# Attention scores on four row groups of TensorE in one set per chunk of heads, and one tanh over four PSUM banks

## The chip, the cores and the metric

The kernel runs on one core of one Trainium2 chip. The metric is the device time of one execution in microseconds (us); the number to be forecast is the median over several executions.

## What is computed

One Flamingo layer with a gate on each half: cross-attention of 8 sequences of 256 tokens (width 256) to 120 keys each, then a mixture of 8 experts of which each token takes 2.

```python
x = x + tanh(g_xattn) * xattn(layernorm(x), ctx, ctx, mask, W_out, scale, log_C)
x = x + tanh(g_ffn) * ffn(layernorm(x), W_gate, W_in, b_in, W_out, b_out)

# xattn, 16 heads of 16 columns
u = einsum('hbqd,hbkd->hbqk', q, k) * scale / sqrt(16)
attn = softmax(where(mask, -inf, tanh(u) * exp(log_C)))
out = concat_heads(einsum('hbqk,hbkd->hbqd', attn, v)) @ W_out.T
```

The change is in the first line of xattn and in its tanh.

## The kernel before, in words

**Stages.** The attention stage handles the 8 batches (b = 0 to 7) in a software pipeline; then come routing (tokens are scattered to rows by expert) and an expert loop that fills the rest of the span. The pipeline's steps b = 0 to 9 are written out by hand: each engine has its own `step(b)` with a fixed order, and semaphores join them. In step b work of four batches is in flight: the queries of b + 1, scores and softmax of b, output projection and second norm of b - 1, gating and routing of b - 2.

**Scores.** The width of 256 is held as two chunks of 128 partitions (`DC` = 2), each with 8 heads. Within a chunk the partitions are four row groups of 32 rows (`RG` = 4, `ROWS` = 32) with two heads each (`PH` = 2); the keys are laid out with zeros so that a product over 32 rows gives one head. Each product is made of three parts (high by high, high by low, low by high: `PARTS`), since operands are split for precision. `scores(b, g)` (line 878) makes one of four groups g of 4 heads with 12 matmuls: 2 heads x 3 parts x 2 row groups, with 32 rows against 256 columns each (line 890). Groups 0 and 2 use row groups 0 and 1 and PSUM banks 0 and 1; groups 1 and 3 use row groups 2 and 3 and banks 2 and 3. So there are two pairs of banks, and a group waits for the tanh two groups earlier:

```python
if b * NG + g >= 2:
    pe.wait_ge(tanh_done, b * NG + g - 1)
```

**Softmax.** On ScalarE, `bounded(b, g)` (line 444) takes tanh of a group's two banks to `probs` (120 x 1024), and `weigh(b, half)` (line 454) takes exp of two groups at once (120 x 2048) in place. `values` (lines 908 and 917) makes the sums and the weighted values of one chunk from it.

**Order by hand around the change.** TensorE's step b: `turn_queries(b+1)` (transposes, line 865), `scores(b,2)`, `spread(b-1)` (928), `gate(b-2)` (960), `scores(b,3)`, `project(b-1)` (938), `values(b,0)`, `rank(b-2)` (971, 972), `scores(b+1,0)`, `scores(b+1,1)`, `turn_xn2(b-1)` (865), `values(b,1)`. In the last batch's step `values(b,1)` stands ahead of `turn_xn2`. ScalarE's step b: `bounded(b,0)`, `bounded(b,1)`, `queries(b+1)` (429), `keep_values(b-1)` (437), `weigh(b,0)`, `bounded(b,2)`, `choice(b-2)` (462), `bounded(b,3)`, `weigh(b,1)`, `xn2_turned(b-1)` (468); DMAs of expert weights are issued from the same engine between some steps (lines 497 and 498 after step 1, 505 and 506 after step 5). VectorE's step b: `invert(b-1)` (575), `split_keys(b+1)`, `low_query(b+1)` (568), `attend(b-1)` (581; waits for `spread`), `choose(b-2)` (607 to 625; waits for `gate`), `norm1(b+2)` (551; steps 0 to 5), `first_weights(b)` (in steps 3 to 7: 663, 666, 670, 670, 675; a first expert's weights are split into parts), `residual(b-1)` (587; waits for `project`) with the second norm's statistics, `slots(b-2)` (waits for `rank`), `norm2(b-1)` (597; waits for GpSimd's `rstd`, 324), whose result `turn_xn2(b-1)` transposes.

Of the kernel before, what the change touches and what calls it, by code (L numbers as in the profile page):

```python
# [6 lines left out]
def flamingo_layer(nc, x, keys_dram, vals_dram, mask_cols, scalars, wo_t, w_gate, w_in, b_in,  # L7
# [12 lines left out]
    B, S, D = x.shape  # L20
    NK = vals_dram.shape[1]
    H = 16
    DH = D // H
    DC = D // P
# [12 lines left out]
    ROWS = 32  # L37
    RG = P // ROWS
    PH = ROWS // DH
    SUMS = DC * PH * ST  # L40
    GH = 4
    AT_START = 18
    IN_GAP = 7
    BEHIND = 3
    NG = H // GH

    SLOT = 256
    SS = SLOT // P
# [11 lines left out]
    with ExitStack() as stack:  # L60
# [351 lines left out]
        @block.scalar  # L412
        def _(act):
            act.dma_start(scal[:, :], scalars.partition_broadcast(P)).then_inc(scal_in, 16)
            act.dma_start(mask_u8[:, :], mask_cols).then_inc(mask_in, 16)
            act.wait_ge(scal_in, 16)
            act.activation(scal2[:, 2:4], scal[:, 2:4], ACT.Tanh).then_inc(scal_done, 1)
            act.activation(scal2[:, 0:1], scal[:, 0:1], ACT.Copy, scale=float(DH) ** -0.5
                           ).then_inc(scal_done, 1)
            act.activation(scal2[:, 1:2], scal[:, 1:2], ACT.Exp).then_inc(c_done, 1)  # L420
            act.wait_ge(scal_done, 2)
            act.wait_ge(c_done, 1)

            def queries(b):

                act.wait_ge(tq_done, b + 1)
                if b >= 2:
                    act.wait_ge(sc_done, (b - 1) * NG)
                act.activation(q_t[b % 2][:, 0, :, :], TQ.rearrange("p (c q) -> p c q", c=DC), ACT.Copy
                               ).then_inc(q_high, 1)  # L430

            def keep_values(b):

                act.wait_ge(av_done, 2 * b + 2)
                if b >= 1:
                    act.wait_ge(proj_done, b)
                act.activation(att_t[:, :, :], AV.rearrange("p (c q) -> p c q", c=DC), ACT.Copy).then_inc(av_kept, 1)

            def bounded(b, g):

                if g == 0 and b >= 2:
                    act.wait_ge(av_done, 2 * (b - 1))
                act.wait_ge(sc_done, b * NG + (g + 1))
                act.activation(probs[:, b % 2, g * GH:(g + 1) * GH, :],  # L444
                               SC[0:NK, 2 * (g % 2):2 * (g % 2) + 2, :].rearrange("k r (h q) -> k (r h) q", q=S),
                               ACT.Tanh, scale=scal2[0:NK, 0:1]).then_inc(tanh_done, 1)

            def weigh(b, half):

                if b == 0 and half == 0:  # L450
                    act.wait_ge(shift_done, 3)
                act.wait_ge(tanh_done, b * NG + (2 * half + 2))
                both = probs[:, b % 2, 2 * half * GH:(2 * half + 2) * GH, :]
                act.activation(both, both, ACT.Exp, bias=key_bias[:, b:b + 1], scale=scal2[0:NK, 1:2]  # L454
                               ).then_inc(exp_done, 1)

            def choice(b):

                act.wait_ge(gap_done, b + 1)
                if b >= 1:  # L460
                    act.wait_ge(pay_done, b)
                act.activation(egap[:, :], gap[:, :], ACT.Exp).then_inc(egap_done, 1)

            def xn2_turned(b):
                act.wait_ge(t2_done, b + 1)
                if b >= 1:
                    act.wait_ge(gate_done, b)
                act.activation(xn2_t[:, :, :], TQ.rearrange("p (c q) -> p c q", c=DC), ACT.Copy
                               ).then_inc(xn2_t_done, 1)

            def step(b):
                if b < B:
                    bounded(b, 0)
                    bounded(b, 1)
                if b + 1 < B:
                    queries(b + 1)
                if 0 <= b - 1 < B - 1:
                    keep_values(b - 1)
                if b < B:
                    weigh(b, 0)  # L480
                    bounded(b, 2)
                if 0 <= b - 2:
                    choice(b - 2)
                if b < B:
                    bounded(b, 3)
                    weigh(b, 1)
                if b == B - 1:
                    keep_values(b)
                if 0 <= b - 1 < B:
                    xn2_turned(b - 1)  # L490

            act.dma_start(wo_sb[:, :, :], wo_t.rearrange("(c p) f -> p c f", p=P)).then_inc(wo_in, 16)
            act.dma_start(wg_sb[:, :, :], w_gate.rearrange("(c p) e -> p c e", p=P)).then_inc(wg_in, 16)
            queries(0)
            step(0)
            step(1)
            act.dma_start(b_in_sb[:, :, :], b_in).then_inc(bias_in, 16)
            act.dma_start(w_in_raw[0][:, :, :], w_in_view[0]).then_inc(w_in_in[0], 16)
            step(2)
            act.dma_start(w_out_raw[0][:, :, :], w_out_view[0]).then_inc(w_out_in[0], 16)  # L500
            step(3)
            act.dma_start(b_out_sb[:, :, :], b_out.partition_broadcast(P)).then_inc(bias_in, 16)
            step(4)
            step(5)
            act.dma_start(w_in_raw[1][:, :, :], w_in_view[1]).then_inc(w_in_in[1], 16)
            act.dma_start(w_out_raw[1][:, :, :], w_out_view[1]).then_inc(w_out_in[1], 16)
            for b in range(6, B + 2):
                step(b)

            def expert(e, i):  # L510
                first = act.value_load(plan[0:1, bass.ds(e, 1)], min_val=0, max_val=MAXT)
                end = act.value_load(plan[0:1, bass.ds(e + E, 1)], min_val=1, max_val=MAXT)
                act.wait_ge(b_in_done, e + 1)
                with act.Fori(first, end) as t:
                    for m in range(0, FC, 2):
                        act.wait_ge(h_done, t * HP + (m // 2 + 1))
                        for out, done in ((hid_parts[:, 0], gelu_high), (hid, gelu_full)):
                            for k in range(2):
                                ins = act.activation(out[:, m + k, :], HB[m // 2][:, k * SLOT:(k + 1) * SLOT],  # L519
                                                     ACT.Gelu, bias=b_in_now[i][:, m + k:m + k + 1])  # L520
                            ins.then_inc(done, 1)

            act.wait_ge(plan_done, 1)
            act.activation(warm[:, :], scal2[:, 0:1], ACT.Gelu)
            with act.Fori(0, NPAIR) as i:
                expert(2 * i, 0)
                expert(2 * i + 1, 1)
        @block.vector
        def _(dve):
# [25 lines left out]
            def split_keys(b):  # L555

                if b >= 2:
                    dve.wait_ge(sc_done, (b - 1) * NG)
                dve.wait_ge(keys_in[b], 16)
                dve.tensor_copy(keys[b % 2][:, 0, :, :], keys_raw[:, b, :, :]).then_inc(khi_done, 1)  # L560
                dve.wait_ge(khi_done, b + 1)
# [298 lines left out]
        def _(pe):  # L860
# [14 lines left out]
                    pe.wait_ge(q_low, b)  # L875
                turn(TQ, xn).then_inc(tq_done, 1)

            def scores(b, g):

                if g == 0:  # L880
                    pe.wait_ge(klo_done, b + 1)
                    pe.wait_ge(q_low, b + 1)
                if b * NG + g >= 2:
                    pe.wait_ge(tanh_done, b * NG + g - 1)
                k, q, c = keys[b % 2], q_t[b % 2], g // 2
                for p in range(PH):
                    for k_part, q_part in PARTS:
                        for r in range(2):
                            rows = slice((2 * (g % 2) + r) * ROWS, (2 * (g % 2) + r + 1) * ROWS)
                            ins = pe.matmul(SC[0:NK, 2 * (g % 2) + r, p * S:(p + 1) * S],  # L890
                                            k[rows, k_part, c * PH + p, :], q[rows, q_part, c, :],
                                            start=((k_part, q_part) == PARTS[0]), stop=((k_part, q_part) == PARTS[-1]))
                ins.then_inc(sc_done, 1)
# [55 lines left out]
            def gate(b):  # L949
                pe.wait_ge(xn2_t_done, b + 1)  # L950
                if b == LATE:
                    pe.wait_ge(tanh_done, B * NG)
                if b < LATE:
                    pe.wait_ge(x2_done, b + 1)
                    if b >= 1:
# [18 lines left out]
            def step(b):  # L974
# [1 line left out]
                if b + 1 < B:  # L976
                    turn_queries(b + 1)
                if b < B:
                    scores(b, 2)
                if 0 <= b - 1 < B:  # L980
                    spread(b - 1)
                if 0 <= b - 2:
                    gate(b - 2)
                if b < B:
                    scores(b, 3)
                if 0 <= b - 1 < B:
                    project(b - 1)
                if b < B:
# [2 lines left out]
                    rank(b - 2)  # L991
                if b + 1 < B:
                    scores(b + 1, 0)
                    scores(b + 1, 1)
                if b == B - 1:
                    values(b, 1)
                if 0 <= b - 1 < B:
# [10 lines left out]
            keep_busy(AT_START)  # L1008
            turn_queries(0)
            scores(0, 0)  # L1010
            scores(0, 1)
            step(0)
            pe.wait_ge(wo_in, 16)
            step(1)
# [102 lines left out]
```

## Time and profile before

| | us |
|---|---|
| executions | 382.72, 382.64, 380.70 (median 382.64) |
| profiled execution, own time | 380.24 |
| its span | 378.5 |
| first and last score matmul group begin at | 11.02, 101.45 |
| first expert matmul begins at | 138.92 |

The span is the time from the first to the last instruction that the profile shows; the profiled execution took 1.7 us more than it. Times in rows are from the span's start. "Busy" is the time in which an engine has an instruction in flight; matmuls overlap one another, so a row's length is not its pace. In the timeline a row is a run of equal instructions: start, length, engine, line, what is written from what, count, and in brackets the idle time before it with what ended it. The chain that ended last is followed back from the last instruction, at each step to what released it.

### The profile page before, as it was taken

The numbers are of one execution on the slowest core, as the hardware profiler recorded it, in microseconds if no ns is written. First come the engines' busy times: TensorE is split into PE (matmuls) and PEld (weight loads), VectorE is DVE, ScalarE is ACT, GpSimd is POOL, SyncE is SP. The second block draws the span as 40 slices with busy tenths as digits, with TensorE's granted clock in tenths as the row PEclk, the third lists the DMA queues.
The fourth block names the chain that finished last, engine by engine and source line by source line (L and its number), as shares of the span: only waits on it lengthen the run. The fifth ranks groups of instructions, "written<-read, shape, count | busy, mean of one in ns | idle before, by whom it ended". The sixth has DMA issues, their size and how long they took to land.

```text
span 378.5 us, 9720 instructions
## 1 busy us (share of the span) xinstructions
PE 338.8 (90%) x3384; PEld 315.0 (83%) x3385; DVE 271.0 (72%) x713; ACT 195.4 (52%) x391; POOL 130.8 (35%) x169
## 2 busy tenths in 40 slices
PE   7799999999983189999999999999999999999990
PEld 7676777677763179999999999999999999999990
DVE  3746787878574228879887879879798888885560
ACT  2787787669731115653356434653366524663340
POOL 2512346543556500443133322433134421333213
PEclk9799999999997569999999999999999999999996
DMA  6998254218112227333829538375228522332122
GB/s 180 302 280 255 83 195 169 72 44 299 66 65 84 106 71 237 56 53 101 239 28 240 114 77 240 52 207 140 43 28 244 110 44 31 73 56 47 38 26 28
DMA packets 35028, 45.63 MB, mean 121 GB/s; under 512 B 3135, under 2 KB 30783, under 8 KB 34879
## 3 DMA queue, kind: packets, MB, share of 16 engines
q1 hardware_dynamic: 24184, 30.30, 27.5%
q0 software_dynamic: 7088, 9.51, 14.1%
q10 hardware_dynamic: 3735, 5.55, 4.8%
q8 instruction: 13, 0.21, 0.2%
q14 instruction: 8, 0.07, 0.1%
HBM read 29.49 MB, written 15.86 MB: 120 GB/s over the span
## 4 chain that ended last, share of the span: by engine, by line
PE 77%; DVE 11%; issue 4%; DMA 3%; POOL 2%; ACT 1%; SPq 0%; POOLq 0%; DVEq 0%
PE bank L1035 29%; PE bank L1048 19%; PE bank L1054 9%; PE bank L865 5%; PE bank L890 3%; PE bank L908 3%; PE bank L917 3%; PE bank L928 2%; PE bank L938 2%; PE bank L960 2%; DVE bn L535 2%; DVE pay L597 1%; DMA x_all<-x 1%; DVE x_all L587 1%; POOL rstd L324 1%
## 5 line engine op out<-in xcount | busy, mean ns | idle before, releaser
L519 ACT ACTIVATE hid_parts<-bank,b_in_now 128x256 fp32r<-128x256 f32 x152 | 66.5, 510 | 124.8 <-PE bank L1035 124.8
L399 POOL DMA_INDIRECT out<-y_sb,dest_i x38 | 69.9, 1840 | 172.5 <-DVE y_sb L843 166.7
L1035 PE MATMUL bank<-xs_t,w_in_sb 128*128 128x256 f32 x912 | 112.2, 282 | 3.3 <-issue 3.0
L1035 PEld LDWEIGHTS bank<-xs_t,w_in_sb 128*128 128x128 f32 x912 | 109.4, 189 | 4.9 <-issue 4.4
L1048 PE MATMUL bank<-w_out_sb,hid_parts 128*128 128x256 f32 x608 | 76.7, 284 | 0.0
L1048 PEld LDWEIGHTS bank<-w_out_sb,hid_parts 128*128 128x128 f32 x608 | 73.3, 189 | 0.0
L519 ACT ACTIVATE hid<-bank,b_in_now 128x256 f32<-128x256 f32 x152 | 67.1, 523 | 0.0
L814 DVE TENSOR_TENSOR hid_parts<-hid,hid_parts 128x512 fp32r<-128x512 f32 x76 | 51.9, 685 | 10.9 <-ACT hid L519 10.7
L1054 PE MATMUL bank<-w_out_sb,hid_parts 128*128 128x256 f32 x304 | 39.0, 281 | 0.0
L1054 PEld LDWEIGHTS bank<-w_out_sb,hid_parts 128*128 128x128 f32 x304 | 37.4, 188 | 0.0
L444 ACT ACTIVATE probs<-bank,scal 120x1024 f32<-120x1024 f32 x32 | 34.6, 1123 | 3.6 <-PE bank L890 2.8
L339 POOL DMA_INDIRECT slot_rows<-pay,slot_i x32 | 32.4, 1014 | 10.2 <-issue 7.0
L454 ACT ACTIVATE probs<-probs,key_bias,scal 120x2048 f32<-120x2048 f32 x16 | 33.7, 2104 | 0.3
L783 DVE CAST xs_t<-bank 128x512 fp32r<-128x512 f32 x20 | 13.8, 691 | 26.1 <-PE bank L865 26.1
L890 PE MATMUL bank<-q_t,keys 32*120 32x256 f32 x384 | 26.7, 300 | 2.0 <-DVE q_t L568 2.0
L890 PEld LDWEIGHTS bank<-q_t,keys 32*120 32x120 f32 x384 | 21.8, 184 | 5.4 <-issue 4.2
L322 POOL TENSOR_SCALAR ve<-mv 128x2 f32<-128x2 f32 x16 | 3.7, 231 | 56.4 <-DVE mv L539 56.3
L693 DVE TENSOR_TENSOR w_in_sb<-w_in_raw,w_in_sb x17 | 20.8, 1225 | 2.6 <-DVE w_in_sb L688 1.7
L703 DVE TENSOR_TENSOR w_out_sb<-w_out_raw,w_out_sb x17 | 20.7, 1217 | 0.0
L1005 PE MATMUL bank<-ident 128*128 128x128 f32 x56 | 11.4, 390 | 10.1 <-DMA slot_rows<-pay,slot_i 8.4
L1005 PEld LDWEIGHTS bank<-ident 128*128 128x128 f32 x56 | 10.9, 299 | 9.8 <-issue 8.5
L843 DVE SCALAR_TENSOR_TENSOR y_sb<-bank,wgt,b_wgt 128x256 f32<-128x256 f32 x38 | 16.8, 479 | 3.1 <-PE bank L1054 2.2
(119 smaller groups left out, 377.9 us busy)
## 6 DMA issues: line engine op xcount, KB each, us to landing
w_in_raw<-w_in SPq DMA_DIRECT2D x6, 1024.0 KB, 5.8
w_out_raw<-w_out SPq DMA_DIRECT2D x6, 1024.0 KB, 9.6
xs<-slot_rows SPq DMA_DIRECT2D x20, 260.0 KB
slot_rows<-pad SPq DMA_DIRECT2D x16, 260.0 KB, 9.0
out<-x_all SPq DMA_DIRECT2D x8, 256.0 KB, 2.4
w_in_raw<-w_in ACTq DMA_DIRECT2D x2, 1024.0 KB, 6.6
w_out_raw<-w_out ACTq DMA_DIRECT2D x2, 1024.0 KB, 8.3
keys_raw<-keys_dram SPq DMA_DIRECT2D x8, 240.0 KB, 10.7
```

Of the source, the lines that this page charges most:

```text
L339: pool.indirect_dma_start(out=slots_dram, out_offset=bass.IndirectOffsetOnAxis(ap=slot_i[b % 2][:, k, s:s + 1], axis=0), in_=pay[b % 2][:, ...
L399: pool.indirect_dma_start(out=out, out_offset=bass.IndirectOffsetOnAxis(ap=dest_i[:, s:s + 1], axis=0), in_=y_sb[:, s, :], in_offset=None, ...
L444: act.activation(probs[:, b % 2, g * GH:(g + 1) * GH, :], SC[0:NK, 2 * (g % 2):2 * (g % 2) + 2, :].rearrange("k r (h q) -> k (r h) q", q=S ...
L454: act.activation(both, both, ACT.Exp, bias=key_bias[:, b:b + 1], scale=scal2[0:NK, 1:2]).then_inc(exp_done, 1)
L519: ins = act.activation(out[:, m + k, :], HB[m // 2][:, k * SLOT:(k + 1) * SLOT], ACT.Gelu, bias=b_in_now[i][:, m + k:m + k + 1])
L693: dve.tensor_tensor(low, raw, high, ALU.subtract)
L814: dve.tensor_tensor(hid_parts[:, 1, 2 * m:2 * m + 2, :], hid[:, 2 * m:2 * m + 2, :], hid_parts[:, 0, 2 * m:2 * m + 2, :], ALU.subtract).th ...
L890: ins = pe.matmul(SC[0:NK, 2 * (g % 2) + r, p * S:(p + 1) * S], k[rows, k_part, c * PH + p, :], q[rows, q_part, c, :], start=((k_part, q_p ...
L1005: pe.matmul(AT[:, 0:P], ident[:, :], ident[:, :], start=True, stop=True)
L1035: ins = pe.matmul(HB[m // 2][:, (m % 2) * SLOT:(m % 2 + 1) * SLOT], w_in_sb[i][:, w_part, c, m * P:(m + 1) * P], xs_t[:, x_part, c, :], st ...
L1048: pe.matmul(YB[s][:, 0:D], hid_parts[:, 0, m, s * P:(s + 1) * P], w_out_sb[i][:, w_part, m, :], start=(m == 0 and w_part == 0), stop=False)
L1054: ins = pe.matmul(YB[s][:, 0:D], hid_parts[:, 1, m, s * P:(s + 1) * P], w_out_sb[i][:, 0, m, :], start=False, stop=(m == FC - 1))
```

## The change

The scores of a whole chunk (8 heads) are made in one set: 24 matmuls, 2 heads x 3 parts x 4 row groups, into all four banks. One tanh of 120 x 2048 then reads the four banks. There are two sets per batch in place of four groups, and a set waits for the tanh of the set just before it. In the orders by hand `scores(b,1)` takes the place of `scores(b,2)`, and the place of `scores(b,3)`, between `gate` and `project`, is empty; `scores(b+1,0)` takes the place of the pair `scores(b+1,0)`, `scores(b+1,1)`. On ScalarE `bounded(b,0)` takes the place of the first two, `bounded(b,1)` that of `bounded(b,2)`, so `choice(b-2)` comes after the whole second tanh. The counts in the other waits on scores and tanh are adapted (`NG` = 4 per batch becomes `DC` = 2).

```diff
-            def bounded(b, g):
+            def bounded(b, c):
...
-                act.wait_ge(sc_done, b * NG + (g + 1))
-                act.activation(probs[:, b % 2, g * GH:(g + 1) * GH, :],
-                               SC[0:NK, 2 * (g % 2):2 * (g % 2) + 2, :].rearrange("k r (h q) -> k (r h) q", q=S),
+                act.wait_ge(sc_done, b * DC + (c + 1))
+                act.activation(probs[:, b % 2, c * CH:(c + 1) * CH, :],
+                               SC[0:NK, :, :].rearrange("k r (h q) -> k (r h) q", q=S),
                                ACT.Tanh, scale=scal2[0:NK, 0:1]).then_inc(tanh_done, 1)
...
                 if b < B:
                     bounded(b, 0)
-                    bounded(b, 1)
...
                     weigh(b, 0)
-                    bounded(b, 2)
+                    bounded(b, 1)
                 if 0 <= b - 2:
                     choice(b - 2)
                 if b < B:
-                    bounded(b, 3)
                     weigh(b, 1)
...
-            def scores(b, g):
+            def scores(b, c):
...
-                if b * NG + g >= 2:
-                    pe.wait_ge(tanh_done, b * NG + g - 1)
-                k, q, c = keys[b % 2], q_t[b % 2], g // 2
+                if b * DC + c >= 1:
+                    pe.wait_ge(tanh_done, b * DC + c)
+                k, q = keys[b % 2], q_t[b % 2]
                 for p in range(PH):
                     for k_part, q_part in PARTS:
-                        for r in range(2):
-                            rows = slice((2 * (g % 2) + r) * ROWS, (2 * (g % 2) + r + 1) * ROWS)
-                            ins = pe.matmul(SC[0:NK, 2 * (g % 2) + r, p * S:(p + 1) * S],
+                        for r in range(RG):
+                            rows = slice(r * ROWS, (r + 1) * ROWS)
+                            ins = pe.matmul(SC[0:NK, r, p * S:(p + 1) * S],
...
                 if b < B:
-                    scores(b, 2)
+                    scores(b, 1)
                 if 0 <= b - 1 < B:
                     spread(b - 1)
                 if 0 <= b - 2:
                     gate(b - 2)
-                if b < B:
-                    scores(b, 3)
                 if 0 <= b - 1 < B:
                     project(b - 1)
...
                     scores(b + 1, 0)
-                    scores(b + 1, 1)
```

## Rows read from the trace of the kernel before

**Rows 1.** The page: engines over the span, and TensorE's clock in 40 slices.
```profile
PE 338.8 (90%) x3384; PEld 315.0 (83%) x3385; DVE 271.0 (72%) x713; ACT 195.4 (52%) x391; POOL 130.8 (35%) x169
...
PEclk9799999999997569999999999999999999999996
```

**Rows 2.** Busy time in a step: PE, PEld, DVE, ACT, POOL, clock, DMA.
```profile
46.00:59.00 13.00, 12.10 (x190) 9.57 (x186) 10.76 (x39) 9.87 (x11) 7.49 (x13) 1.00 0.45 144
```

**Rows 3.** The chain that ended last, step 2 (39.46) and step 3: start, us, what.
```profile
39.46 1.93 PE bank L938 x8
...
48.37 0.90 PE bank L890 x11
...
53.13 1.14 DVE w_in_sb L663
...
54.27 0.67 DVE x_all L587
...
57.29 0.81 DVE pay L597 x2
```

**Rows 4.** Timeline of TensorE: the transposes that close step 3.
```profile
58.14 0.66 PE L865 MATMUL bank<-ident,pay 128*128 128x128 f32 x4 [0.90 <-DVE pay L597]
```

**Rows 5.** Timeline of TensorE: two score groups back to back, and what follows.
```profile
20.24 1.32 PE L890 MATMUL bank<-q_t,keys 32*120 32x256 f32 x24
21.49 1.08 PE L908 MATMUL bank<-probs,ones_pad 120*32 120x128 f32 x32
```

**Rows 6.** Page, tanh and exp: line, engine, shape, count, busy us, mean ns.
```profile
L444 ACT ACTIVATE probs<-bank,scal 120x1024 f32<-120x1024 f32 x32 | 34.6, 1123 | 3.6 <-PE bank L890 2.8
...
L454 ACT ACTIVATE probs<-probs,key_bias,scal 120x2048 f32<-120x2048 f32 x16 | 33.7, 2104 | 0.3
```

**Rows 7.** Timeline of ScalarE, then of TensorE: the first exp, and who waited.
```profile
14.51 2.10 ACT L454 ACTIVATE probs<-probs,key_bias,scal 120x2048 f32<-120x2048 f32 x1
...
16.67 1.94 PE L908 MATMUL bank<-probs,ones_pad 120*32 120x128 f32 x32 [0.84 <-ACT probs L454]
```

**Rows 8.** Timeline of ScalarE: the tanh pairs that open steps 1, 2, 3, 5, 6, 7.
```profile
21.25 2.12 ACT L444 ACTIVATE probs<-bank,scal 120x1024 f32<-120x1024 f32 x2 [0.50 <-PE bank L890]
...
34.31 2.12 ACT L444 ACTIVATE probs<-bank,scal 120x1024 f32<-120x1024 f32 x2 [0.36 <-issue]
...
46.44 2.11 ACT L444 ACTIVATE probs<-bank,scal 120x1024 f32<-120x1024 f32 x2
...
72.07 2.11 ACT L444 ACTIVATE probs<-bank,scal 120x1024 f32<-120x1024 f32 x2
...
85.32 2.12 ACT L444 ACTIVATE probs<-bank,scal 120x1024 f32<-120x1024 f32 x2 [0.41 <-issue]
...
97.40 2.11 ACT L444 ACTIVATE probs<-bank,scal 120x1024 f32<-120x1024 f32 x2
```

**Rows 9.** Timeline of TensorE: scores(b,2) of the same steps.
```profile
23.95 0.96 PE L890 MATMUL bank<-q_t,keys 32*120 32x256 f32 x12
...
35.70 0.97 PE L890 MATMUL bank<-q_t,keys 32*120 32x256 f32 x12
...
48.30 0.97 PE L890 MATMUL bank<-q_t,keys 32*120 32x256 f32 x12
...
73.93 0.96 PE L890 MATMUL bank<-q_t,keys 32*120 32x256 f32 x12
...
86.67 0.96 PE L890 MATMUL bank<-q_t,keys 32*120 32x256 f32 x12
...
98.68 0.97 PE L890 MATMUL bank<-q_t,keys 32*120 32x256 f32 x12
```

**Rows 10.** Timeline of VectorE: attend in steps 1 and 2, residual in step 6.
```profile
26.11 0.69 DVE L581 TENSOR_TENSOR att_t<-att_t,bank 128x512 f32<-128x512 f32 x1 [0.73 <-PE bank L928]
...
37.87 0.69 DVE L581 TENSOR_TENSOR att_t<-att_t,bank 128x512 f32<-128x512 f32 x1 [0.23 <-PE bank L928]
...
92.38 0.75 DVE L587 SCALAR_TENSOR_TENSOR x_all<-bank,scal,x_all 128x512 f32<-128x512 f32 x1 [0.38 <-PE bank L938]
```

More of the change, by code:

```diff
@@ L40, in flamingo_layer @@
     SUMS = DC * PH * ST
-    GH = 4
+    CH = H // DC
     AT_START = 18
@@ L44, in flamingo_layer @@
     BEHIND = 3
-    NG = H // GH
     SLOT = 256
@@ L427, in queries @@
                 if b >= 2:
-                    act.wait_ge(sc_done, (b - 1) * NG)
+                    act.wait_ge(sc_done, (b - 1) * DC)
                 act.activation(q_t[b % 2][:, 0, :, :], TQ.rearrange("p (c q) -> p c q", c=DC), ACT.Copy
@@ L437, in keep_values @@
                 act.activation(att_t[:, :, :], AV.rearrange("p (c q) -> p c q", c=DC), ACT.Copy).then_inc(av_kept, 1)
-            def bounded(b, g):
-                if g == 0 and b >= 2:
+            def bounded(b, c):
+                if c == 0 and b >= 2:
                     act.wait_ge(av_done, 2 * (b - 1))
-                act.wait_ge(sc_done, b * NG + (g + 1))
-                act.activation(probs[:, b % 2, g * GH:(g + 1) * GH, :],
-                               SC[0:NK, 2 * (g % 2):2 * (g % 2) + 2, :].rearrange("k r (h q) -> k (r h) q", q=S),
+                act.wait_ge(sc_done, b * DC + (c + 1))
+                act.activation(probs[:, b % 2, c * CH:(c + 1) * CH, :],
+                               SC[0:NK, :, :].rearrange("k r (h q) -> k (r h) q", q=S),
                                ACT.Tanh, scale=scal2[0:NK, 0:1]).then_inc(tanh_done, 1)
@@ L451, in weigh @@
                     act.wait_ge(shift_done, 3)
-                act.wait_ge(tanh_done, b * NG + (2 * half + 2))
-                both = probs[:, b % 2, 2 * half * GH:(2 * half + 2) * GH, :]
+                act.wait_ge(tanh_done, b * DC + (half + 1))
+                both = probs[:, b % 2, half * CH:(half + 1) * CH, :]
                 act.activation(both, both, ACT.Exp, bias=key_bias[:, b:b + 1], scale=scal2[0:NK, 1:2]
@@ L557, in split_keys @@
                 if b >= 2:
-                    dve.wait_ge(sc_done, (b - 1) * NG)
+                    dve.wait_ge(sc_done, (b - 1) * DC)
                 dve.wait_ge(keys_in[b], 16)
@@ L876, in turn_queries @@
                 turn(TQ, xn).then_inc(tq_done, 1)
-            def scores(b, g):
-                if g == 0:
+            def scores(b, c):
+                if c == 0:
                     pe.wait_ge(klo_done, b + 1)
                     pe.wait_ge(q_low, b + 1)
-                if b * NG + g >= 2:
-                    pe.wait_ge(tanh_done, b * NG + g - 1)
-                k, q, c = keys[b % 2], q_t[b % 2], g // 2
+                if b * DC + c >= 1:
+                    pe.wait_ge(tanh_done, b * DC + c)
+                k, q = keys[b % 2], q_t[b % 2]
                 for p in range(PH):
                     for k_part, q_part in PARTS:
-                        for r in range(2):
-                            rows = slice((2 * (g % 2) + r) * ROWS, (2 * (g % 2) + r + 1) * ROWS)
-                            ins = pe.matmul(SC[0:NK, 2 * (g % 2) + r, p * S:(p + 1) * S],
+                        for r in range(RG):
+                            rows = slice(r * ROWS, (r + 1) * ROWS)
+                            ins = pe.matmul(SC[0:NK, r, p * S:(p + 1) * S],
                                             k[rows, k_part, c * PH + p, :], q[rows, q_part, c, :],
@@ L951, in gate @@
                 if b == LATE:
-                    pe.wait_ge(tanh_done, B * NG)
+                    pe.wait_ge(tanh_done, B * DC)
                 if b < LATE:
@@ L1010, in _ @@
             scores(0, 0)
-            scores(0, 1)
             step(0)
```

## The prediction

> **What bounds the kernel now.** I read the page first: TensorE is busy 90% of the span and its clock is at the full level in all but a few slices [rows 1]. That share is mostly the expert loop, which the change does not touch. What a score set is worth has to be read in the attention stage, so I took the busy time of one pipeline step: in 13 us TensorE has 12.10 us of instructions in flight, VectorE 10.76, ScalarE 9.87 [rows 2]. That looks like a TensorE bound. The chain of waits says otherwise. In step 3 it goes along TensorE up to the score group and through spread and gate, and then leaves it: VectorE's choice of experts, the split of expert weights (53.13), residual (54.27), the second norm (57.29) [rows 3], and only then back to TensorE for the closing transposes. TensorE has stood idle 0.90 us before these [rows 4]. So TensorE's work after gate (`scores(b,3)`, `project`, `values(b,0)`, `scores(b+1,0)` and its partner) lies beside VectorE's chain in steps 3 to 7; only what comes between the closing transposes and gate is on the path in every step. In step 2, which has no weight split, the chain keeps to TensorE through `project` [rows 3].
>
> **The change, part by part.**
>
> *Fewer, wider sets.* A lone group of 12 takes 0.90 us of the chain [rows 3]. Two groups back to back take 21.49 - 20.24 = 1.25 us, not 1.80, since the second uses the other row groups and already runs beside the first [rows 5]. A set of 24 on four row groups has as many rounds as a lone group, so I take 0.90 us; its bounds are 0.90 and those 1.25. Where the pair `scores(b+1,0)`, `scores(b+1,1)` becomes one set, 0.35 us of TensorE goes. In steps 1 to 6 this place is ahead of the closing transposes, where TensorE waits anyway [rows 4]: worth nothing there. It counts once, in step 0, where `values(0,1)` follows at once [rows 5]: -0.35.
>
> By the Trainium skill (TensorE: Matmul & The Clock Gate, Measured speedup vs the span model) a pack spans one matmul plus about 4 ns for each further tile. Two further row groups in six rounds would then add an estimated 0.05 us a set, some 0.3 us over the seven sets that open steps 1 to 7; no row before shows a set issued in that order.
>
> *The empty place of `scores(b,3)`* takes 0.90 us off TensorE between gate and project. Where VectorE sets the end (steps 3, 4, 5, 7), project comes earlier and waits for nobody's sake: 0. In step 1 project cannot start before attend has ended, at 26.11 + 0.69 = 26.80 [rows 10], which is where it starts now: 0 beyond the -0.35. Steps 2 and 6 follow below.
>
> *One tanh for two.* 32 tanh of 1024 columns average 1123 ns, 16 exp of 2048 average 2104 ns [rows 6]; a pair of tanh lasts 2.11 to 2.12 us from first start to last end [rows 8]. I take 2.11 for the wide one. Bounds: 2.10, as the exp, and two lone ones, 2.25. ScalarE gains nothing, and the queries and values that it copies next come when they do now. `choice` comes after the whole second tanh, about 1.1 us later, but what it makes is read only after residual's statistics, later still: 0.
>
> *The new wait.* This is the cost. `scores(b,1)` needs all four banks, so it waits for the whole tanh that opens step b, where `scores(b,2)` now waits for its first half. From an end on ScalarE to a start on TensorE takes 16.67 - 14.51 - 2.10 = 0.06 us [rows 7]. The wait is the tanh's start + its length + 0.06 - TensorE's arrival [rows 8, 9]:
> step 1: 21.25 + 2.12 + 0.06 = 23.43, arrival 23.95 - 0.35 = 23.60: none;
> step 2: 36.49 - 35.70 = 0.79;
> step 3: 48.61 - 48.30 = 0.31; step 5: 74.24 - 73.93 = 0.31, and step 4 is like both: 0.31;
> step 6: 87.50 - 86.67 = 0.83;
> step 7: 99.57 - 98.68 = 0.89.
> Steps 2 and 6 are longer because ScalarE issues weight DMAs ahead of that tanh (its row is marked idle for issue), step 7 because there are no more queries to transpose first. Both sides of a difference hang on the same closing transposes, so a step that is late hands on its lateness and the differences add up. Behind the waiting set stand spread and gate, for which VectorE's attend and choose wait.
>
> What each step keeps of it. Steps 3, 4, 5 and 7 have VectorE on the path from gate on, without a gap, so they keep all: 3 x 0.31 + 0.89 = 1.82. Step 2 is on TensorE's path: 0.79 of wait against 0.90 of the empty place. Attend, now ending at 37.87 + 0.69 = 38.56 [rows 10], would end at 39.35, just ahead of project's present place in the chain, 39.46: 0. In step 6 VectorE waits 0.38 us for project before residual [rows 10]; choose and the weight split ahead of it come 0.83 later and use that up, while project keeps its place: 0.83 - 0.38 = 0.45.
>
> *Scores of batch 0.* Set 1 of batch 0 starts about 1 us later than group 2 does, but its tanh waits for the first exp, which ends at 16.61 [rows 7]: 0.
>
> **Sum:** -0.35 + 0 + 1.82 + 0.45 = +1.92 us. Against the profiled execution's own 380.24 us this gives 382.2. The runs shown have a median of 382.64, 2.4 us higher (two of the four executions are near 380.5, two near 382.7); on that median the forecast is 384.5 us, +0.5%. About 0.5% (1.9 us) is also what a measurement of this kernel can tell from no change, so the forecast lies on that line.
>
> **Rivals.**
>
> *TensorE sets the pace after all.* For it: 12.10 of 13 us [rows 2]. Then each of the seven steps would save 0.90 + 0.35 = 1.25 us, 8.8 in all: 373.9 us. Against it: TensorE's 0.90 us of idling at the end of a step [rows 4], and that the tanh ends after TensorE arrives in six steps of seven [rows 8, 9]. It decides if TensorE's arrival is late enough that the tanh is over, as in step 1 alone. 6%.
>
> *The wait is paid in full everywhere.* The serial hand-over from matmuls to tanh to matmuls sets the pace in all six steps, with nothing given back in 2 and 6: 0.79 + 3 x 0.31 + 0.83 + 0.89 - 0.35 = +3.1, 385.7 us. It decides where attend or VectorE, delayed by the wait, hold project back by as much as the empty place frees; step 2 is within 0.1 us of that, which speaks for it; VectorE's 0.38 us of slack in step 6 [rows 10] speaks against. 15%. The Trainium skill (TensorEngine Tiling (Array Packing), PSUM Bottleneck) warns of this side: faster tiles leave the emptying of PSUM as the bottleneck, and it advises both ScalarE and VectorE for it.
>
> *The wait is absorbed.* VectorE or TensorE catch up within a step in slack that I take for used, and only the -0.35 stays: 382.3 us. For it: steps close with TensorE idle [rows 4]. Against: that idling is VectorE's chain running late, which the wait delays further. 13%.
>
> *Clock.* With more idling in the attention stage, TensorE could fall to the lower of its levels (1.2 for 2.4 GHz), as it does near the start and near the routing [rows 1]. There line 908's group takes 1.94 us against 1.08 [rows 5, 7]; a step's 10.9 us of remaining work (12.10 - 1.25) would take up to twice as long, +4 to +9 us, 389 to 394. Against: each step would still be about 85% busy. 5%.
>
> *The set does not run on four row groups at once*, but as two pairs one after the other: 0.90 more in the set that is on the path in steps 2 to 7, +5.4 us, about 390. Against: two groups overlap already [rows 5]. 3%.
>
> **The numbers.** The forecast has the remaining 58%. Its own spread: handovers and a tanh up to 0.14 longer in six steps, a set between 0.90 and 1.25 long, against the two levels of the executions seen; so 382.2 to 386.0, of which a bit more than half (34 of 58) is within 0.5% of 382.64 and the rest above. Slower by over 0.5%: 24 + 15 + 5 + 3 = 47%. Within: 34 + 11 of the absorbed case = 45%. Faster: 6 + 2 = 8%. The range 382.0 to 386.4 takes in the forecast, the full payment and the absorbed case; TensorE's pace, the clock and the serial set stay outside.
>
> **What the profile would show.** Right: score sets of 24 in about 1.0 to 1.1 us of timeline; one tanh of about 2.1 us; score sets of steps 2 to 7 preceded by idling that ends with tanh (0.3 in steps 3 to 5, 0.8 to 0.9 in 2, 6, 7); 1.2 to 1.7 us of idling ahead of the closing transposes; VectorE as busy as before; the first expert matmul near 140.8 in place of 138.92. Wrong: a closing-transpose idle time that shrinks (TensorE's pace), no tanh ahead of the sets, lower clock digits in slices 3 to 11, or an expert loop of another length.

## The result and the profile after

Over 20 executions the changed kernel has a median of 384.88 us (382.85 to 390.1), the kernel before 382.68 (380.55 to 386.24); the ratio is 1.0066, 95% interval 1.0038 to 1.0093. So the change made the kernel slower, by 2.2 us in the medians. The ratios, here and below, leave out executions more than 1.5% above the fastest of their kernel and the medians do not, so 1.0066 is not the ratio of these two medians.

The execution that was profiled first took 388.44 us (span 386.4), the slower end of those 20. A second profile of the same program took 383.15 us (span 381.3). I read the change from the second and come back to the first. The page of the first: engines, clock, tanh and exp:

```profile
PE 333.3 (86%) x3384; PEld 309.8 (80%) x3385; DVE 271.1 (70%) x713; ACT 193.2 (50%) x375; POOL 130.7 (34%) x169
...
PEclk9799899999998567999999999999999999999996
...
L443 ACT ACTIVATE probs<-bank,scal 120x2048 f32<-120x2048 f32 x16 | 31.5, 1968 | 5.4 <-PE bank L887 3.3
L453 ACT ACTIVATE probs<-probs,key_bias,scal 120x2048 f32<-120x2048 f32 x16 | 33.5, 2096 | 0.1
```

Against [rows 1] TensorE's busy time fell by 5.5 us (338.8 to 333.3; to 330.4 in the second profile), and the span did not follow: what was saved lay where TensorE waits. The tanh of 2048 columns averages 1968 ns, shorter than the exp of the same size and than the pair of halves [rows 6, 8].

Where the time came from shows in the steps. I take a step as the time from one group of closing transposes to the next; its first row before is that of [rows 4].

| start of the closing transposes, us | step 1 | 2 | 3 | 4 | 5 | 6 | 7 |
|---|---|---|---|---|---|---|---|
| before | 32.66 | 45.25 | 58.14 | 70.88 | 83.62 | 96.21 | 108.89 |
| changed, second profile | 32.23 | 45.45 | 58.45 | 71.36 | 84.28 | 97.56 | 110.99 |
| step longer by | -0.43 | +0.63 | +0.11 | +0.17 | +0.18 | +0.69 | +0.75 |
| forecast | -0.35 | 0 | +0.31 | +0.31 | +0.31 | +0.45 | +0.89 |

Steps 2 to 7 are 2.53 us longer together. With step 1 step 7 is reached 2.10 us later, and the first expert matmul begins at 141.37 in place of 138.92. The first column is counted from the span's start and cannot be read to 0.4 us: three profiles of the order before reach step 1's transposes at 32.02, 32.66 and 33.59, four of the changed order at 32.13 to 32.96. The last digit of step 3 is uncertain too: it took 12.89 us in this profile of before and 12.82 in two others of its order.

The saving that step 1 was to show can be read at its own place, where one set now stands for the pair of [rows 5]:

```profile
20.13 0.99 PE L887 MATMUL bank<-q_t,keys 32*120 32x256 f32 x24
21.06 1.08 PE L905 MATMUL bank<-probs,ones_pad 120*32 120x128 f32 x32
```

What follows begins 0.93 us after the set, 1.25 after the pair, and from there to the closing transposes both kernels take 11.17 us: 0.32 us saved. The timeline of TensorE of the second profile, the set of step 2, then step 3 from its set on:

```profile
35.90 0.98 PE L887 MATMUL bank<-q_t,keys 32*120 32x256 f32 x24 [0.56 <-ACT probs L443]
...
48.66 0.97 PE L887 MATMUL bank<-q_t,keys 32*120 32x256 f32 x24
...
50.56 0.96 PE L957 MATMUL bank<-wg_sb,xn_t 128*128 128x8 f32 x8
52.36 1.97 PE L935 MATMUL bank<-wo_sb,att_t 128*128 128x256 f32 x8 [0.85 <-DVE top_i L608]
...
58.45 0.66 PE L862 MATMUL bank<-ident,pay 128*128 128x128 f32 x4 [1.20 <-DVE pay L594]
```

Two things are to be seen. The set is as cheap as it was meant to be: 24 matmuls in 0.97 us, as a lone group of 12 [rows 9]. And what was freed behind gate is idle time: project stands there 0.85 us, released by VectorE's top_i, so that it starts 1.80 us after gate, as before the change. Step 3 ends with 1.20 us of idling ahead of the closing transposes, 0.90 before [rows 4]. Gate and project before the change, then the end of top_i on VectorE, before and changed:

```profile
50.19 0.96 PE L960 MATMUL bank<-wg_sb,xn_t 128*128 128x8 f32 x8
...
51.99 1.98 PE L938 MATMUL bank<-wo_sb,att_t 128*128 128x256 f32 x8
```

```profile
51.68 0.17 DVE L611 FIND_INDEX8 top_i<-top_v,bank 128x8 uint32<-128x8 f32 x1
```

```profile
52.05 0.16 DVE L608 FIND_INDEX8 top_i<-top_v,bank 128x8 uint32<-128x8 f32 x1
```

So in both kernels project starts 0.14 to 0.15 us after top_i has ended. Before the change `scores(b,3)` filled just the time up to there.

The tanh that opens steps 2 and 3 in the timeline of ScalarE:

```profile
33.88 1.97 ACT L443 ACTIVATE probs<-bank,scal 120x2048 f32<-120x2048 f32 x1 [0.36 <-issue]
...
46.64 1.96 ACT L443 ACTIVATE probs<-bank,scal 120x2048 f32<-120x2048 f32 x1
```

46.64 + 1.96 = 48.60, and the set begins at 48.66. The chain that ended last now runs through it, transposes, the copy, tanh, set, gate, where in [rows 3] it stayed on TensorE:

```profile
45.45 0.67 PE bank L862 x4
46.15 0.38 ACT xn_t L467
46.64 1.97 ACT probs L443
48.66 0.97 PE bank L887 x17
49.63 1.09 PE bank L925 x8
50.72 0.81 PE bank L957 x8
52.77 0.73 DVE xn L548 x2
```

The first profile has two further losses. In the chain of step 2, issuing the first expert's weight DMA from ScalarE took 1.78 us, against 0.46 in the profile of before and in the second:

```profile
33.56 1.78 ACTq L495
35.45 1.98 ACT probs L443
37.47 1.34 PE bank L887 x21
38.81 2.01 PE bank L925 x8
```

TensorE stood idle 1.87 us ahead of that set, and in the next stretch its granted clock was at the lower of its two levels for most of the time (0.59 on average from 38 to 42 us). Step 2 took 16.09 us there, 13.22 in the second profile. The clock was low again while the first expert tile ran; from the first expert matmul to the end it took 242.0 us against 239.9.

### The profile page after: what moved, and what is told of

Same layout as the page of the kernel before. It is cut to its first block, busy times and chain, and to the rows that moved or that the text cites. A ratio compares the mean times of both kernels' runs of the same rounds, so it can differ in the third digit from the quotient of the medians.

```text
span 386.4 us, 9704 instructions
## 1 busy us (share of the span) xinstructions
PE 333.3 (86%) x3384; PEld 309.8 (80%) x3385; DVE 271.1 (70%) x713; ACT 193.2 (50%) x375; POOL 130.7 (34%) x169
## 4 chain that ended last, share of the span: by engine, by line
PE 72%; DVE 11%; issue 5%; ACT 5%; DMA 3%; POOL 2%; ACTq 1%; SPq 0%; POOLq 0%; DVEq 0%
PE bank L1028 29%; PE bank L1041 19%; PE bank L1047 9%; PE bank L862 4%; ACT probs L443 4%; PE bank L925 3%; PE bank L887 2%; PE bank L935 2%; PE bank L957 2%; DVE bn L532 2%; DVE pay L594 1%; PE bank L905 1%; DMA x_all<-x 1%; PE bank L914 1%; DVE x_all L584 1%
## 5 line engine op out<-in xcount | busy, mean ns | idle before, releaser
L1028 PE MATMUL bank<-xs_t,w_in_sb 128*128 128x256 f32 x912 | 114.6, 286 | 3.9 <-issue 3.0
L1028 PEld LDWEIGHTS bank<-xs_t,w_in_sb 128*128 128x128 f32 x912 | 111.9, 193 | 5.5 <-issue 4.4
L443 ACT ACTIVATE probs<-bank,scal 120x2048 f32<-120x2048 f32 x16 | 31.5, 1968 | 5.4 <-PE bank L887 3.3
L453 ACT ACTIVATE probs<-probs,key_bias,scal 120x2048 f32<-120x2048 f32 x16 | 33.5, 2096 | 0.1
L887 PE MATMUL bank<-q_t,keys 32*120 32x256 f32 x384 | 16.9, 310 | 6.2 <-ACT probs L443 4.0
L935 PE MATMUL bank<-wo_sb,att_t 128*128 128x256 f32 x64 | 15.7, 389 | 6.8 <-DVE top_i L608 5.9
L887 PEld LDWEIGHTS bank<-q_t,keys 32*120 32x120 f32 x384 | 13.4, 193 | 9.8 <-ACT probs L443 6.1
```

The lines of the kernel that those rows point to most:

```text
L443: act.activation(probs[:, b % 2, c * CH:(c + 1) * CH, :], SC[0:NK, :, :].rearrange("k r (h q) -> k (r h) q", q=S), ACT.Tanh, scale=scal2[0 ...
L887: ins = pe.matmul(SC[0:NK, r, p * S:(p + 1) * S], k[rows, k_part, c * PH + p, :], q[rows, q_part, c, :], start=((k_part, q_part) == PARTS[ ...
L935: ins = pe.matmul(AT[:, s * D:(s + 1) * D], att_t[:, c, s * P:(s + 1) * P], wo_sb[:, c, :], start=(c == 0), stop=(c == DC - 1))
L1028: ins = pe.matmul(HB[m // 2][:, (m % 2) * SLOT:(m % 2 + 1) * SLOT], w_in_sb[i][:, w_part, c, m * P:(m + 1) * P], xs_t[:, x_part, c, :], st ...
```

## The experiments

Each was timed in five rounds beside the kernel before on the same chip. Three chips were used, so experiments are compared by their ratios, or by the steps of their profiles.

**The changed kernel again** (no edit).

> The changed kernel once more, for a second profile. Theory W (the waits): TensorE waits for the wide tanh ahead of spread and gate in steps 2 to 7, and the place freed between gate and project is worth nothing, because project waits there for choose. Then the ratio to before is again about 1.006; the score sets of steps 3 to 5 stand 0.1 to 0.2 us behind the tanh, those of steps 2, 6 and 7 0.6 to 0.75 us, and the closing transposes of step 7 begin 1.8 to 2.3 us later than before. Rival C (clock): the waits cost little, the loss is TensorE at its lower level around the first expert tiles or in the attention stage; then the closing transposes of step 7 are within 0.7 us of before and the expert loop is longer. Rival M (merging): the set on four row groups or the wide tanh is itself slower than its two halves.

Ratio 1.0059 (1.0023 to 1.0096). The rows are those of the second profile above: sets after the tanh in steps 3 to 5 with 0.11 to 0.18 us lost, steps 2, 6 and 7 with 0.63 to 0.75, 2.53 us together. Rival C does not stand as the main cause: of 2.8 us of span, 2.10 are there when step 7 is reached, at the full clock.

**The set behind gate.**

```diff
-                if b < B:
-                    scores(b, 1)
                 if 0 <= b - 1 < B:
                     spread(b - 1)
                 if 0 <= b - 2:
                     gate(b - 2)
+                if b < B:
+                    scores(b, 1)
```

> The changed kernel with scores(b,1) moved behind spread and gate. Theory W: the tanh is over when TensorE gets there, spread and gate come 0.7 to 0.9 us earlier in steps 2 to 7 than in the kernel before, and the set of 0.90 us fits into the 0.85 us that project waits for choose; VectorE's chain, then held by low_query, starts 0.7 us earlier in steps 3 to 5, 0.2 to 0.8 in the others: about -4.5 us against before, 378.2 us, ratio 0.988. Rival M: the merging costs as it does now, 384.5 to 385, 1.006. Rival C: as the changed kernel, within 1 us.

Ratio 0.9869 (0.9818 to 0.992), 376.62 us. The same merged set and tanh, moved by two groups, turn the loss into a gain. Timeline of TensorE, step 3:

```profile
46.24 1.06 PE L925 MATMUL bank<-inv_sum,sel 128*128 128x128 f32 x8
...
47.13 0.96 PE L957 MATMUL bank<-wg_sb,xn_t 128*128 128x8 f32 x8
...
48.02 0.97 PE L887 MATMUL bank<-q_t,keys 32*120 32x256 f32 x24
...
49.08 1.97 PE L935 MATMUL bank<-wo_sb,att_t 128*128 128x256 f32 x8
...
55.90 0.66 PE L862 MATMUL bank<-ident,pay 128*128 128x128 f32 x4 [1.92 <-DVE pay L594]
```

Gate starts 3.84 us after the closing transposes of step 2 (43.29), where it took 50.56 - 45.45 = 5.11 in the changed kernel. The set fills the place that stood idle, and project follows 1.06 us after the set's start, with no wait that the timeline lists. Timeline of VectorE in the same step:

```profile
47.07 0.69 DVE L565 TENSOR_TENSOR q_t<-bank,q_t 128x512 fp32r<-128x512 f32 x1
47.68 0.68 DVE L578 TENSOR_TENSOR att_t<-att_t,bank 128x512 f32<-128x512 f32 x1
48.27 0.24 DVE L604 MAX8 top_v<-bank 128x8 f32<-128x8 f32 x2
...
50.20 0.74 DVE L548 TENSOR_SCALAR xn<-x_all,mv,rstd 128x256 f32<-128x256 f32 x2 [0.63 <-POOL rstd L323]
```

Low_query, attend and choose now follow each other without a gap; before, attend waited for spread (in step 2 as in [rows 10]). Steps 2 to 7 are 0.60, 0.28, 0.80, 0.81, 0.55 and 0.61 us shorter than before. Step 3 gives least; there norm1 waits 0.63 us for GpSimd's rstd, which it does not in steps 2, 4 and 5.

**Narrow groups side by side.**

```diff
                 if b < B:
                     scores(b, 2)
+                    scores(b, 3)
                 if 0 <= b - 1 < B:
                     spread(b - 1)
                 if 0 <= b - 2:
                     gate(b - 2)
-                if b < B:
-                    scores(b, 3)
```

> The kernel before, narrow groups and narrow tanh kept, with scores(b,3) moved right behind scores(b,2), ahead of spread. Theory W: TensorE now waits there for the second narrow tanh, 0.3 us in steps 3 to 5 and 0.75 to 0.9 in steps 2, 6, 7, some 0.14 a step more than with the wide tanh: +2 to +3.5 us, 384.5 to 386, ratio 1.005 to 1.009, though nothing is merged. Rival M: no change, 382.7, since nothing is merged. Rival C: about +2 too, but in the expert loop.

Ratio 1.0196 (1.0155 to 1.0236), median 390.13. Nothing is merged, and it is slower than the merged kernel, so Rival M falls. The size is missed: the profiled execution is the fastest of six (386.06) and has the long issue too, 1.74 us. Its steps 3 to 7 take 13.17, 13.10, 13.09, 13.42 and 13.57 us, 0.14 to 0.19 more than the changed kernel's, as expected; together they cost 2.7 us against before. Step 2 with that issue costs 2.05 us more, about 1 us lies in step 1 and behind the transposes of step 7, and the other five executions took a further 2.6 to 5.4 us that no trace shows.

**Narrow groups behind gate.**

```diff
-                if b < B:
-                    scores(b, 2)
                 if 0 <= b - 1 < B:
                     spread(b - 1)
                 if 0 <= b - 2:
                     gate(b - 2)
                 if b < B:
+                    scores(b, 2)
                     scores(b, 3)
```

> The kernel before with scores(b,2) moved behind gate, next to scores(b,3). Theory W: the order alone gains: spread and gate 0.7 to 0.9 us earlier; the two groups together take 1.25 us where project waits 0.85, so project comes up to 0.4 us later than with the wide set: -3.5 to -4.5 us against before, 378 to 379, ratio 0.988 to 0.991, and up to 1 us slower than the wide set behind gate. Rival M: 1 to 2 us faster than the wide set behind gate.

Ratio 0.9899 (0.9848 to 0.9949), 377.81 us: the order alone carries most of the gain. The medians are 1.2 us apart and the intervals overlap. In the two profiles the narrow groups are 0.15 us slower in steps 2 and 6 and within 0.05 us of the wide set in the others, and the wide set timed once more (the last experiment) is at 0.989. So an advantage of the wide set in this place is not shown.

**One copy more ahead of the tanh, in both kernels.**

```diff
...
                 act.activation(xn2_t[:, :, :], TQ.rearrange("p (c q) -> p c q", c=DC), ACT.Copy
                                ).then_inc(xn2_t_done, 1)
+                if b < B - 2:
+                    if b == 0:
+                        act.wait_ge(wo_in, 16)
+                    if b >= 1:
+                        act.wait_ge(extra_done, b)
+                    act.activation(extra[:, :, :], wo_sb[:, :, :], ACT.Copy).then_inc(extra_done, 1)
```

> The changed kernel with one more copy (512 columns, result unused) on ScalarE ahead of the tanh that opens steps 2 to 7; by the other copies some 0.5 us each. Theory W: that tanh is on the path, so all six are paid: +2.9 us over the changed kernel, ratio to before about 1.013. Rival C: the tanh is not on the path, at most +0.7.

> The same additional copy in the kernel before. Theory W: there TensorE needs the first half of the pair only and arrives 0.6 to 0.7 us after it in steps 3 to 5, so the copy is hidden in these; it costs 0.3 us in step 2 and 0.4 in step 7: +0.7 us, ratio 1.002. If the tanh that opens a step were on the path before the change too, +2.9, 1.008.

(The lines not shown declare `extra` and its semaphore.) In the changed kernel, ratio 1.0069 (1.0038 to 1.0099): the expected 1.013 was missed, and the ratio does not tell this kernel from the changed one (1.0066, 1.0059). The steps do; the profiled execution took 385.44 us, 2.3 more than that of the second profile. Timelines of ScalarE and TensorE, step 3:

```profile
46.57 0.62 ACT L476 ACTIVATE extra<-wo_sb 128x512 f32<-128x512 f32 x1
47.09 1.96 ACT L445 ACTIVATE probs<-bank,scal 120x2048 f32<-120x2048 f32 x1
...
49.10 0.98 PE L895 MATMUL bank<-q_t,keys 32*120 32x256 f32 x24 [0.60 <-ACT probs L445]
```

Steps 3, 4, 5 and 7 are longer than the second profile's by 0.51, 0.52, 0.52 and 0.51 us (13.51, 13.43, 13.44, 13.94): each pays the whole copy. Steps 2 and 6 pay nothing (13.25, 13.27), since there the copy runs while ScalarE's queue issues the weight DMAs. So in place of the expected 2.9 us there are four payments, 2.06.

In the kernel before, ratio 0.9982 (0.9947 to 1.0017): no cost, where 0.7 us was expected. The same place in its trace, and the group of step 7:

```profile
48.35 0.62 ACT L477 ACTIVATE extra<-wo_sb 128x512 f32<-128x512 f32 x1
48.87 2.11 ACT L446 ACTIVATE probs<-bank,scal 120x1024 f32<-120x1024 f32 x2
...
50.21 0.96 PE L898 MATMUL bank<-q_t,keys 32*120 32x256 f32 x12
...
100.97 0.97 PE L898 MATMUL bank<-q_t,keys 32*120 32x256 f32 x12 [0.34 <-ACT probs L446]
```

TensorE starts its group at 50.21 while the pair of tanh still runs to 50.98; steps 3 to 6 keep their length (12.82, 12.75, 12.76, 12.61). Steps 2 and 7 were longer in this profile, of an execution of 387.5 us, and give no price of the copy: step 2 (13.57) had an issue of 1.68 us, and in step 7 (15.60) the granted clock fell behind gate (0.61 on average from 106 to 112 us). In step 7 the group did wait 0.34 us for the tanh, near the 0.4 expected. So in steps 3 to 5 the change put on the path a tanh that had lain beside it; in step 7 it had been close.

**The wide tanh cut in two.**

```diff
-                act.activation(probs[:, b % 2, c * CH:(c + 1) * CH, :],
-                               SC[0:NK, :, :].rearrange("k r (h q) -> k (r h) q", q=S),
-                               ACT.Tanh, scale=scal2[0:NK, 0:1]).then_inc(tanh_done, 1)
+                for half in range(2):
+                    h0 = c * CH + half * CH // 2
+                    ins = act.activation(probs[:, b % 2, h0:h0 + CH // 2, :],
+                                         SC[0:NK, 2 * half:2 * half + 2, :].rearrange("k r (h q) -> k (r h) q", q=S),
+                                         ACT.Tanh, scale=scal2[0:NK, 0:1])
+                ins.then_inc(tanh_done, 1)
```

> The changed kernel with the wide tanh cut into two of 1024 columns that both come after the whole set, the set waiting for the second. A pair lasted 2.11 us, the wide one 1.97: Theory W: +0.14 us in each of steps 2 to 7, +0.8 us over the changed kernel, ratio to before 1.008. Rival M: no change or faster than the changed kernel.

Ratio 1.0099 (1.006 to 1.0138), median 386.85. Steps 3 to 7 take 13.14, 13.05, 13.07, 13.42 and 13.57 us, 0.14 to 0.15 more than with the wide tanh. Timeline of ScalarE:

```profile
47.84 2.11 ACT L445 ACTIVATE probs<-bank,scal 120x1024 f32<-120x1024 f32 x2
```

These steps are those of the narrow groups side by side, within 0.05 us each: merging the matmuls gives nothing measurable on the path there, merging the tanh 0.14 us a step.

**The weight-DMA issues behind the exp, in both kernels.**

```diff
+            def weights(b):
+                if b == 2:
+                    act.dma_start(b_in_sb[:, :, :], b_in).then_inc(bias_in, 16)
+                    act.dma_start(w_in_raw[0][:, :, :], w_in_view[0]).then_inc(w_in_in[0], 16)
+                if b == 6:
+                    act.dma_start(w_in_raw[1][:, :, :], w_in_view[1]).then_inc(w_in_in[1], 16)
+                    act.dma_start(w_out_raw[1][:, :, :], w_out_view[1]).then_inc(w_out_in[1], 16)
...
                     weigh(b, 1)
+                weights(b)
...
-            act.dma_start(b_in_sb[:, :, :], b_in).then_inc(bias_in, 16)
-            act.dma_start(w_in_raw[0][:, :, :], w_in_view[0]).then_inc(w_in_in[0], 16)
             step(2)
...
             step(5)
-            act.dma_start(w_in_raw[1][:, :, :], w_in_view[1]).then_inc(w_in_in[1], 16)
-            act.dma_start(w_out_raw[1][:, :, :], w_out_view[1]).then_inc(w_out_in[1], 16)
```

> The changed kernel with ScalarE's weight-DMA issues of steps 2 and 6 moved behind the step's last exp, off the way to the tanh. Theory W: the waits of steps 2 and 6 shrink by about 0.45 us each, to those of steps 3 to 5: about -0.9 us, ratio to before 1.003 to 1.004. The executions of the changed kernel near 388 us go if they come from the issue that took 1.78 us there in place of 0.46; if they come from TensorE's clock alone they stay.

> The kernel before with ScalarE's weight-DMA issues of steps 2 and 6 moved behind the step's last exp. Theory W: there scores(b,2) needs the first half of the pair only, which is over 0.2 us before TensorE arrives even with the issues ahead of it: 0 to -0.3 us, ratio 0.999 to 1.000. If the issues cost as much before the change as after it, -0.9, 0.998 or less.

In the changed kernel the ratio to before is 1.0000 (0.9968 to 1.0033), median 382.72, somewhat more gained than expected. Steps 2 and 6 take 12.74 and 12.76 us, 0.48 and 0.52 less than in the second profile; the others stay. Its 12 executions lie between 381.3 and 385.4 us, where 8 of the 20 of the changed kernel were above 386. In the kernel before the ratio is 0.9991 (0.9957 to 1.0025), and step 2 (12.59 both times) and step 6 (12.59 both times) do not move: there the issues were hidden. So about 1 us of the loss are DMA issues that the change laid open. The slower executions probably are too, but that is not shown: only profiled executions have a trace, and a long issue stands in four of them, one of which is the kernel before with the additional copy, where step 2 was 0.98 us longer.

**The set cut by head.**

```diff
-            def scores(b, c):
+            def scores(b, c, heads=range(PH)):
...
-                for p in range(PH):
+                for p in heads:
...
-                ins.then_inc(sc_done, 1)
+                if heads[-1] == PH - 1:
+                    ins.then_inc(sc_done, 1)
...
                 if b < B:
-                    scores(b, 1)
+                    scores(b, 1, [0])
...
                     gate(b - 2)
+                if b < B:
+                    scores(b, 1, [1])
```

> The changed kernel with the set cut by head: the 12 matmuls of the first head of each row group stay ahead of spread, the 12 of the second go into the place between gate and project. Theory W: the wait stays, but some 0.4 us of TensorE's work leaves the way to gate in steps 1 to 7 and fits into the 0.85 us that project waits there for choose: -2.4 to -2.8 us against the changed kernel, ratio to before 0.998 to 1.000. If that place were not free, project would be later by what spread is earlier: no change against the changed kernel, 1.006.

Ratio 0.9972 (0.9934 to 1.001). Timeline of TensorE, step 3:

```profile
52.34 0.62 PE L887 MATMUL bank<-q_t,keys 32*120 32x256 f32 x12
52.90 1.16 PE L926 MATMUL bank<-inv_sum,sel 128*128 128x128 f32 x8
53.89 0.96 PE L958 MATMUL bank<-wg_sb,xn_t 128*128 128x8 f32 x8
54.78 0.62 PE L887 MATMUL bank<-q_t,keys 32*120 32x256 f32 x12
55.70 1.97 PE L936 MATMUL bank<-wo_sb,att_t 128*128 128x256 f32 x8 [0.30 <-DVE top_i L608]
```

Half of the set behind gate only shortens project's waiting, 0.85 to 0.30 us, and steps 3 to 7 are 0.35 to 0.37 us shorter than the changed kernel's. The place is free, and its worth depends on what is put there. (In the profiled execution, 385.26 us, step 2 again holds a long issue, 1.31 us, and took 16.50 us.)

**Set behind gate with the issues moved, and without.** The edit is the sum of two above.

> The wide set behind gate and the weight-DMA issues of steps 2 and 6 behind the step's last exp. Theory W: in step 2 VectorE's low_query waits 0.30 us for ScalarE's queries with the issues ahead of them, in step 6 about as much; -0.3 to -0.8 us against the wide set behind gate alone, about 376 us, ratio to before 0.984 to 0.986.

> The wide set behind gate once more, on the same chip as the version with the issues moved: ratio 0.986 to 0.988, and 0.001 to 0.002 above that version.

With the issues moved: ratio 0.9856 (0.9809 to 0.9902), median 376.51; without: 0.989 (0.9853 to 0.9927), median 378.03. Steps 2 and 6 take 11.62 and 11.63 us with, 11.97 and 12.03 without, 0.75 us together; the others agree, except where the second one's clock fell once in step 4 (13.26 against 11.93). The two intervals overlap; the 0.75 us of these two steps is what shows a gain from the issues. Both versions beat both kernels: with the issues moved, 1.4% faster than before.

## Why the prediction was right, and where its steps were not

The result, 384.88 us, is 0.4 from the forecast of 384.5, and the cause is the one named: TensorE waits for the whole tanh ahead of spread and gate. But two terms of the sum were wrong, and they nearly cancelled: the tanh was taken too long by 6 x 0.14 = 0.84 us, and 0.79 + 0.38 = 1.17 us were counted as given back that were not. That the forecast came within 0.4 us is therefore partly luck, the more so as the median holds the 8 executions above 386 us, for which the sum has no term.

- **The new wait** was there in all six steps, at the place and with the cause forecast; the one additional copy shows it from both sides, 0.51 to 0.52 us a step in steps 3, 4, 5 and 7 after the change, nothing in steps 3 to 5 before. Its size was too high by 0.14 us a step: I took 2.11 us for the wide tanh, and it takes 1.97. The lower bound given, 2.10 from the exp, did not hold it: the exp reads SBUF and one operand more (`key_bias`, [rows 6]), so it was no bound for a tanh out of PSUM. With 1.97 the wait of step 3 is 0.17, and the step lost 0.11 (0.18 against the two other profiles of the order before); steps 4 and 5 lost 0.17 and 0.18, step 7 0.75 = 0.89 - 0.14.
- **The empty place of scores(b,3)** is the step that failed: "Step 2 is on TensorE's path: 0.79 of wait against 0.90 of the empty place", with 0 as the balance. I let project follow at attend's end, and passed over its second wait: gate and project write the same PSUM bank, so project waits until VectorE's top_i has read gate's result. It starts 1.80 us after gate before and after the change, so the empty place gives back nothing, and step 2 paid its whole wait: 0.79 - 0.14 = 0.65 with both corrections, 0.63 measured. Step 6 follows by the same correction: with project as late as gate, VectorE's 0.38 us of slack stays and the wait is paid, 0.83 - 0.14 = 0.69, as measured. Residual in step 6 of the second profile, against [rows 10]:

```profile
93.72 0.75 DVE L584 SCALAR_TENSOR_TENSOR x_all<-bank,scal,x_all 128x512 f32<-128x512 f32 x1 [0.38 <-PE bank L935]
```

- So **the rival of the full payment** was nearer in mechanism: with the shorter tanh 0.65 + 3 x 0.17 + 0.69 + 0.75 = 2.60 in steps 2 to 7, where 2.53 were measured; the forecast's own terms for these steps come to 2.27. I gave it 15% because I looked for what holds project in attend and VectorE's order, not in the bank.
- **The one saving** was sized well: -0.35 forecast, 1.25 - 0.93 = 0.32 us measured at its place (the -0.43 of step 1 as a whole is within the scatter of the start); the sets occupied 0.90 to 0.93 us. By the Trainium skill's 4 ns for each further tile (TensorE: Matmul & The Clock Gate, Measured speedup vs the span model) it would have been an estimated 0.95; the set's rows are 0.97 us long against 0.96 to 0.97 of a lone group, so the trace shows less.
- **TensorE's pace** was rightly ruled out: its busy time in the corresponding 13 us fell from 12.10 us [rows 2] to 10.86, and nothing was gained. **The absorbed wait** too: closing idle times grew, to 0.96 to 1.20 us in steps 2 to 6, though not to the 1.2 to 1.7 us that I expected to see.
- **Clock** was given 5%. It is not the cause of the step losses, but in the first profile it followed a wait made long by a DMA issue, and cost on top of it: step 2 was 2.87 us longer there than in the second profile, the issue 1.32.
- The Trainium skill warns that faster tiles can leave the emptying of PSUM as the bottleneck (TensorEngine Tiling (Array Packing), PSUM Bottleneck), and the trace agrees: the four banks are filled in 0.97 us and emptied in 1.97, and with one set of banks the next filling waits. The remedy that worked was other TensorE work in between, not a second engine, which no run tried.

## What to carry to other kernels

Widening a producer and its consumer over a double buffer removes the double buffer: look up which work stands between the two, and put the work that needs nothing of them there. Before a freed place is counted as a gain, list every wait of the instruction behind it, those for a shared bank too. Small issues on a queue are free only as long as the instruction behind them is not waited for; after a change they have to be looked at again.

## What the runs showed of the hardware beyond that

- A tanh of 120 x 2048 out of four PSUM banks took 1968 ns on average, two of 1024 back to back 2.11 us, an exp of 2048 out of SBUF, with one operand more, 2096 ns.
- Issuing one and the same 1 MB weight DMA from ScalarE's queue took 0.45 to 0.46 us in ten profiles and 1.31 to 1.78 us in four (1.31, 1.68, 1.74, 1.78). What it waits for was not found.
- A copy on ScalarE ran at no cost beside its queue's issuing of DMAs: with it, steps 2 and 6 of the changed kernel took 13.25 and 13.27 us, without it 13.22 and 13.28.
